# Layer 0's offset convolution as one unshifted product with shifted copies by DMA, in a four-layer pre-activation network

## What was changed

1. Layer 0's offsets. One product of each half image, with no shift and 54 output rows (2 images x 3 outputs x 9 taps), is written to rows of 54 partitions (`tap_rows`): 4 products for both images in place of 36. ScalarE copies them to an image with a border (`rows`), nine DMAs from SBUF to SBUF (`move`) copy each tap's six rows from its shifted start into `pool_v`, ScalarE copies those to tiles (`tap_tiles`), and the eight products of `offsets` now have 54 rows to add. In the steady passes the product stands at hook (0, 3) and `offsets` at (1, 3), where the partial products stood at (0, 2) and (0, 7) and `offsets` at (1, 1).
2. The copies to `strip8` go from GpSimd to ScalarE, and the blocks of the first image use four PSUM banks in turn in place of two.
3. The end of layer 3: the residual of the next layer 0's first image, its statistics and its normalisation come earlier; the pooling's first step stands ahead of the second residual, and the second image's normalisation later.

```diff
+        moved = pool_v[0:ROWS].rearrange("p r c -> p (r c)")
...
+        def block_bank(s, n):
+
+            return (psT[:, n % 2, :], psO0[:, n % 2, :])[n // 2 % 2 if s == 0 else 0]
...
+            def move(j):
+
+                sp.wait_ge(rows_ready.sem, rows_ready.at(j, 1))
+                for k in range(K9):
+                    first = EDGE * (k // 3) + k % 3
+                    sp.dma_start(pool_v[k:k + ROWS - K9 + 1:K9].rearrange("p r c -> p (r c)"), rows[k:k + ROWS - K9 + 1:K9, first:first + H * EDGE])\
+                        .then_inc(moved_landed.sem, 16)
...
+                    move(i + 1)
...
-            def strips(i, s):
-
-                wait_apart(pool, (pooled_ready, pooled_ready.at(i, s + 1)), (q_blkp, q_blkp.at(i, TILES * s)))
-                whole = img[s][:]
-                windows = bass.AP(whole.tensor, whole.offset, [whole.ap[0], [QR, STRIPS * SIDES], [PW, PW], [1, QB]])
-                nc.gpsimd.tensor_copy(strip8[:], windows).then_inc(strip8_ready.sem, 1)
...
+                used = C if n else ROWS
+                table = tab[0:used, T_SEL:T_SEL + m] if n else tab[0:used, T_SUM:T_SUM + m]
                 for t in range(TILES):
-                    last = mm(ps[s][:, 4 + m * t:4 + m * t + m], off_parts[s][:, C * t:C * t + C],
-                              tab[:, T_SEL:T_SEL + m], start=True, stop=True)
+                    last = mm(ps[s][:, 4 + m * t:4 + m * t + m], off_parts[s][0:used, C * t:C * t + C], table,
+                              start=True, stop=True)
...
-                    if o >= 2:
-
-                        pe.wait_ge(q_blk.sem, q_blk.at(i, o - 1))
-                    dst = psT[:, n % 2, :]
+                    turns = 2 if s else 4
+                    if n >= turns:
+
+                        pe.wait_ge(q_blk.sem, q_blk.at(i, o - turns + 1))
+                    dst = block_bank(s, n)
...
-            def start_parts(j, s):
-
-                offset_parts(s, img[s], w0off[:, K9 * s:K9 * s + K9, :])
+            def tap_rows():
+
+                for s in range(2):
+                    for h in range(2):
+                        last = mm(psT[C2 * h:C2 * h + C2, h, :], w0rows[:, s, :],
+                                  img[s][:, PAD + 16 * h:PAD + 16 * h + 16, PAD:PAD + W],
+                                  start=(s == 0), stop=(s == 1), skip_group_check=True)
+                last.then_inc(rows_product.sem, 1)
...
-                            hooks[0, 2] = lambda: next_parts(0)
-                            hooks[0, 7] = lambda: next_parts(1)
-                            hooks[1, 1] = next_offsets
-                            hooks[1, 4] = lambda: start_far(i + 1)
+                            hooks[0, 3] = next_rows
+                            hooks[1, 3] = next_offsets
+                            hooks[1, 6] = lambda: start_far(i + 1)
...
-                fill(24, 33)
+                fill(24, 28)
+                if more:
+                    group_mean(i, "L1A", order)
+                fill(28, 32)
                 pe.wait_ge(l3_wss.sem, l3_wss.at(i, 1))
                 for h in range(2):
                     half(P_GATE + h, h, wss, xc)
-                fill(33, 34)
-                if more:
-                    group_mean(i, "L1A", order)
-                fill(34, 36)
+                fill(32, 36)
...
+            def tap_rows(j):
+
+                act.wait_ge(rows_product.sem, rows_product.at(j, 1))
+                image = rows[:, 0:EDGE * EDGE].rearrange("p (r c) -> p r c", c=EDGE)
+                for h in range(2):
+                    last = copy(image[:, 1 + 16 * h:17 + 16 * h, 1:1 + W],
+                                psT[C2 * h:C2 * h + ROWS, h, :].rearrange("p (r c) -> p r c", c=W))
+                last.then_inc(rows_ready.sem, 1)
+
+            def tap_tiles(j):
+
+                act.wait_ge(moved_landed.sem, moved_landed.at(j, 16 * K9))
+                image = moved.rearrange("p (r c) -> p r c", c=EDGE)
+                for b in range(2):
+                    last = copy(off_parts[0][0:ROWS].rearrange("p (j b r c) -> p j b r c", b=2, j=STRIPS, c=SW)[:, :, b],
+                                image[:, 16 * b:16 * b + 16, 0:W].rearrange("p r (j c) -> p j r c", c=SW))
                 last.then_inc(parts_ready.sem, 1)
...
+            def strips(i, s):
+
+                act.wait_ge(pooled_ready.sem, pooled_ready.at(i, s + 1))
+                act.wait_ge(q_blkp.sem, q_blkp.at(i, TILES * s))
+                whole = img[s][:]
+                windows = bass.AP(whole.tensor, whole.offset, [whole.ap[0], [QR, STRIPS * SIDES], [PW, PW], [1, QB]])
+                copy(strip8[:], windows).then_inc(strip8_ready.sem, 1)
...
                 parts(i, 2)
+                strips(i, 0)
                 for s in range(2):
                     if s:
+                        strips(i, 1)
                         blocks(i, s, range(2))
...
                     normalise(i, "S1", order)
+                    tap_rows(i + 1)
+                    wide(i + 1, 1, i, order)
                 normalise(i, "L2A", order)
                 if more:
-                    parts(i + 1, 0)
-                    wide(i + 1, 1, i, order)
+                    tap_tiles(i + 1)
                     start_masks(i + 1)
...
+                        if v == 1 and h == 0 and more:
+                            residual0(i + 1, 0)
                 own.step(v_.tensor_tensor(st3[:, 4:5], st3[:, 0:1], st3[:, 3:4], ALU.add))
                 own.settle()
                 v_.tensor_scalar(wss, blk64, st3[:, 4:5], 1.0 / N, ALU.mult, ALU.mult).then_inc(l3_wss.sem, 1)
                 if more:
-                    residual0(i + 1, 0)
+                    affine_var(own, "L1A", order)
                 dve.wait_ge(l3_act.sem, l3_act.at(i, P_MEAN + 1))
                 v_.scalar_tensor_tensor(tmp3, at[:], 1.0, xm[:], ALU.mult, ALU.mult, accum_out=st3[:, 1:2])\
                     .then_inc(l3_csum.sem, 1)
                 if more:
-                    affine_var(own, "L1A", order)
+                    affine_scale(own, "L1A", order)
                 dve.wait_ge(l3_act.sem, l3_act.at(i, P_GATE + 1))
                 v_.tensor_tensor(sm, sg, xc[:], ALU.mult).then_inc(l3_maps.sem, 1)
-
-                if more:
-                    affine_scale(own, "L1A", order)
                 dve.wait_ge(l3_csig.sem, l3_csig.at(i, 1))
                 v_.tensor_scalar(wo2, woT[:, :, 1, :], st3[:, 2:3], None, ALU.mult).then_inc(l3_maps.sem, 1)
...
                         .then_inc(y_ready.sem, 1)
...
                 if more:
+                    pool3(own, 0, 0, i, order)
                     residual0(i + 1, 1)
-                    pool3(own, 0, 0, i, order)
-                    pool3(own, 0, 1, i, order)
+                    for part in range(1, 4):
+                        pool3(own, 0, part, i, order)
                     affine_var(own, "L1B", order)
-                    pool3(own, 0, 2, i, order)
-                    affine_scale(own, "L1B", order)
-                    pool3(own, 0, 3, i, order)
                 store_ready(0)
                 if more:
+                    affine_scale(own, "L1B", order)
                     for part in range(4):
                         pool3(own, 1, part, i, order)
                 store_ready(1)
...
+    tab[0:ROWS, T_SUM:T_SUM + 6] = p[0:ROWS, None] // K9 == np.arange(6)
...
+    def tap_rows(w):
+
+        z = np.zeros((C, 2, C2), np.float32)
+        for s in range(2):
+            z[:, s, 3 * K9 * s:3 * K9 * (s + 1)] = w.reshape(3, C, K9).transpose(1, 0, 2).reshape(C, 3 * K9)
+        return z
```

More of the change, by code:

```diff
@@ L53 @@
 C2 = 64
+ROWS = 6 * K9
+EDGE = W + 2
 TAPS = 5
@@ L75 @@
 T_ORG = T_SEL + 32
-T_DUP = T_ORG + 4 * TILES
+T_SUM = T_ORG + 4 * TILES
+T_DUP = T_SUM + 6
 TAB_N = T_DUP + PAIRS * C
@@ L114, in settle, with conv_preact_kernel @@
         self.eng.wait_ge(self.steps.sem, self.steps.at(self.i, self.n))
-def conv_preact_kernel(nc, x_d, ident_d, tab_d, vec_d, offb_d, w0off_d, w0dw_pw_d, w1off_d, w1_d, w2_d, r2_d,
+def conv_preact_kernel(nc, x_d, ident_d, tab_d, vec_d, offb_d, w0rows_d, w0dw_pw_d, w1off_d, w1_d, w2_d, r2_d,
                        win_d, win2T_d, cb1T_d, cb2T_d, kh_d, kv_d, woT_d, out_d):
@@ L137, in conv_preact_kernel @@
         offb = sb("offb", [C, 30])
-        w0off = sb("w0off", [C, 2 * K9, 32])
+        w0rows = sb("w0rows", [C, 2, C2])
+        rows = sb("rows", [ROWS, EDGE * EDGE + 4])
         pwT = sb("pwT", [C, C])
@@ L204, in conv_preact_kernel @@
         psum2 = GTs[:].rearrange("p b q -> p (b q)")
-        u3 = sb("u3", [C, N])
+        u3 = strip8[:].rearrange("p j r c -> p (j r c)")[:, 0:N]
         xc = sb("xc", [C, N])
@@ L237, in conv_preact_kernel @@
         yout_free = signal("yout_free", 2)
+        moved_landed = Signal(sem("moved_landed"), 16 * K9, 0)
         y_stored = [Signal(sem(f"y_stored{s}"), 16, 0) for s in range(2)]
@@ L253, in conv_preact_kernel @@
         strip8_ready = signal("strip8_ready", 2)
```

(48 more changed lines are left out.)

## The program it belongs to

```python
x = x + L0(gn(x))   # om = conv3x3(x, w_off: 3 outputs) + b_off; bilinear sampling at the offsets
                    # om[:,0:2], times sigmoid(om[:,2]); depthwise 3x3, then 1x1
x = x + L1(gn(x))   # avg_pool3, 18 offsets and 9 masks by conv3x3, deformable conv3x3
x = x + L2(gn(x))   # conv3x3 with weights made from `weight` and `r_matrix`
x = x + L3(gn(x))   # 1x1 in; 7-tap depthwise, 5 per-head kernels by tanh, horizontal then vertical
                    # weighted sums `attn`; x_conv branch; two sigmoid gates; 1x1 out
```

```python
om[o, r, c] = b[o] + sum over k in 0..8 and channels i of w_off[o, i, k] * gn(x)[i, r + k//3 - 1, c + k%3 - 1]   # o in 0..2
```

## The kernel as it stood

| what | before |
|---|---|
| median of 3 runs | 1766.04 us (1764.35 to 1767.16) |
| the profiled execution: its own time, its span | 1768.83 us, 1767.0 us |
| PE busy | 1633.1 us, 92% of the span |
| DVE busy, ACT busy, POOL busy | 1158.3, 618.6, 91.6 us |
| PE products of layer 0's offsets (L474, `w0off`), all passes | 76.6 us in 576 records |
| ACT's two copies of their partial sums (128x512 each), one pass | 1.08 us |
| one steady pass (start of L474 on `w1off` at 528.63 us, and again at 738.65 us) | 210.02 us |
| DVE products for layer 1's sampling (L1539, `GTs`), mean of one | 842 ns |
| granted TensorE clock, mean | 0.973 |

### Its profile

One profiled execution on the slowest core, in us unless ns is written; L12 is line 12 of the kernel. 1 busy time (PEld: TensorE's weight loads), 2 busy tenths in 40 slices (PEclk: granted clock), 3 DMA queues, 4 the chain that ended last, 5 costly groups with the idle time before them and its releaser, 6 DMA issues.

```text
span 1767.0 us, 23435 instructions
## 1 busy us (share of the span) xinstructions
PE 1633.1 (92%) x7764; PEld 839.7 (48%) x7764; DVE 1158.3 (66%) x2139; ACT 618.6 (35%) x1034; POOL 91.6 (5%) x92
## 2 busy tenths in 40 slices
PE   3969999899998999899998999989999899989975
PEld 1636453555435554365533745345543555436522
DVE  4368359864688457883497834986458845788356
ACT  2126124442344413353243612434234441334222
POOL 2010000100000000100001000010000100010000
PEclk8989999999999999999999999999999999999988
DMA  3000000100001000000001000010000100000000
GB/s 114 13 13 2 1 1 1 50 1 1 1 1 50 1 1 1 26 25 1 1 1 50 2 1 1 1 50 2 2 0 1 50 1 1 1 12 14 0 0 24
DMA packets 7114, 23.07 MB, mean 13 GB/s; under 512 B 1232, under 2 KB 1808, under 8 KB 6928
## 3 DMA queue, kind: packets, MB, share of 16 engines
q1 hardware_dynamic: 6928, 20.75, 3.1%
HBM read 12.36 MB, written 8.39 MB: 12 GB/s over the span
## 4 chain that ended last, share of the span: by engine, by line
issue 73%; PE 13%; DVE 7%; POOL 4%; ACT 2%; POOLq 0%; DVEq 0%; ACTq 0%
PE psN L474 3%; POOL gst L432 3%; PE psO L501 2%; PE psN L501 1%; PE psN L578 1%; PE psN L699 1%; PE psO L699 1%; DVE pool_v L1339 1%; POOL strip L440 1%; PE psM L586 1%; PE psO L474 1%; ACT xq L914 1%; PE psN L831 1%; DVE samp L1614 1%; DVE yout L1690 1%
## 5 line engine op out<-in xcount | busy, mean ns | idle before, releaser
L501 PE MATMUL psN<-xn,w 128*128 128x512 f32 x576 | 277.1, 604 | 0.9 <-DVE yout L1361 0.9
L501 PE MATMUL psO<-samp,w 128*128 128x512 f32 x576 | 272.0, 604 | 0.0
L1096 ACT ACTIVATE samp<-psN,vec 128x512 f32<-128x512 f32 x160 | 110.0, 688 | 129.9 <-PE psN L831 129.9
L1269 DVE COPY xblk<-psN 120x256 f32<-120x256 f32 x128 | 54.3, 424 | 144.5 <-PE psN L543 144.5
L501 PEld LDWEIGHTS psO<-samp,w 128*128 128x128 f32 x576 | 100.7, 190 | 98.0 <-issue 91.5
L914 ACT ACTIVATE samp<-psN 128x576 f32<-128x576 f32 x192 | 117.9, 677 | 60.6 <-PE psN L611 60.6
L501 PEld LDWEIGHTS psN<-xn,w 128*128 128x128 f32 x576 | 98.8, 189 | 81.8 <-issue 81.4
L936 ACT ACTIVATE xn<-x,gst 128x1024 f32<-128x1024 f32 x32 | 40.2, 1257 | 268.3 <-DVE gst L1214 268.3
L699 PE MATMUL psN<-img,w 128*128 128x512 f32 x288 | 133.4, 609 | 0.0
L699 PE MATMUL psO<-img,w 128*128 128x512 f32 x288 | 133.0, 603 | 0.0
L611 PE MATMUL psN<-GQt,xq 64*128 64x144 f32 x1536 | 122.5, 297 | 9.3 <-ACT samp L914 7.5
(11 more groups left out here) (152 smaller groups left out, 2410.7 us busy)
## 6 DMA issues: line engine op xcount, KB each, us to landing
xin<-in_x SPq DMA_DIRECT2D x16, 512.0 KB, 3.4
out<-yout SPq DMA_DIRECT2D x16, 512.0 KB, 3.7
w<-in_w SPq DMA_DIRECT2D x2, 576.0 KB, 5.2
samp<-in_r SPq DMA_DIRECT2D x1, 576.0 KB, 6.7
tab<-in_tab SPq DMA_DIRECT2D x1, 510.0 KB, 5.0
kh_w<-in_kh SPq DMA_DIRECT2D x1, 320.0 KB, 5.8
kv_w<-in_kv SPq DMA_DIRECT2D x1, 320.0 KB, 5.9
w0off<-in_w0off SPq DMA_DIRECT2D x1, 288.0 KB, 5.0
```

The costliest lines, as they stand in the source:

```text
L501: last = mm(dst[:, h, :], wgt[:, k, :], rhs(h, k), start=(k == 0), stop=(k == K9 - 1))
L1096: nc.scalar.activation(out, bank(m)[0:out.shape[0]], fn, **kw).then_inc(l3_act.sem, 1)
L1269: v_.tensor_copy(xblk[b][:].rearrange("p h c -> p (h c)"), psT[0:BLK, 1, 0:2 * C])\
```

## Measured

The edit saved 2.7% of the run time.

| what | before | changed |
|---|---|---|
| median | 1766.60 us (1764.35 to 1769.85, 4 runs) | 1718.35 us (1715.04 to 1723.52, 4 runs) |
| ratio, with its 95% interval | | 0.9728 (0.9699 to 0.9758) |
| the profiled execution: its own time, its span | 1768.83, 1767.0 us | 1719.42, 1717.6 us |
| PE, DVE, ACT, POOL busy | 1633.1, 1158.3, 618.6, 91.6 us | 1591.8, 1141.4, 659.3, 50.2 us |
| granted TensorE clock, mean | 0.973 | 0.958 |

The kernel is 48 us faster; 63 us were forecast, with 1703 us as the likeliest time and 1683 to 1732 us as the range.

What follows compares the result with a forecast made beforehand. TensorE, busy for 92% of the span, was taken as the bound. 5.3 us at the offsets and 3.7 at the turn, together 9 us over seven turns, is 63 us: 1766 minus 63 is 1703 us, between 1683 and 1732.

Steps and rivals of the forecast that it cites:

- two terms of the sum: Gains in each pass: 5.3 us left at layer 0's offsets, 3.7 us at the turn of the pass.
- the turn of the pass: Where TensorE waits 1.18, 1.98 and 2.02 us for VectorE between passes; a gain of 3.7 us a pass was counted.
- removed products are worth their full length: Layer 1's second convolution, where TensorE doesn't wait: 9.3 us of partial products become 1.98 us, removing about 7.3 us a pass.
- TensorE would wait 2 us for the moved rows: At the summing products: copies and nine DMAs take 10 us, the nine products between the hooks cover about 8.
- the wait costs only itself: At the summing products: a wait of 2 us is subtracted from 7.3, so 5.3 us are left.
- a far longer wait: Nine DMAs land slowly, some 2 us each; TensorE waits 18 us or more, clock falls: about 1800 us; slower 0.04.
- the turn would give 3.7 us a pass: Turn of the pass: first two waits removed, VectorE early for the sampling, four banks shorten the transposes' waits; 3.7 us.
- GpSimd's copies hold up VectorE: At the turn, strip copies delay VectorE: one product, 0.84 us in the mean, lasted 2.41 us beside one.
- start and last pass add little: Outside the seven turns, the kernel's start and last pass add little to the gain of 63 us.

## Review

### Why the prediction was right, and which terms were off

The direction and the range held: 1703 us was forecast in a range of 1683 to 1732 us, and 1718 us was measured. The size of the gain was 48 us, not 63, and two terms of the sum were wrong in opposite directions: over seven passes the offsets gave 22 us less than forecast and the turn of the pass 10 us more. That the time lies so far inside the range is in part luck: with the turn as forecast it would have been some 1728 us.

**The main cause.** TensorE's program sets the time of a pass (it is busy for 92% of the span before and 93% after), and the change takes work and waits out of it at two places. The larger is the turn of the pass: with the strips on ScalarE, four banks and the new order at layer 3's end, but the offsets as before, the kernel took 1731.6 us (ratio 0.979), 35 us less: TensorE waits less for VectorE, 3.7 us a pass, and layer 1's sampling behind it takes 1.4 us less. The smaller is layer 0's offsets: their new way alone on the kernel before gave 1752.2 us (ratio 0.992), 15 us less. They add up to 50 us, and both together gave 48.

**That removed products are worth their full length: right.** In the changed kernel with the summing products (the eight that add the 54 rows up) moved three products of layer 1 later, where TensorE waits for nothing ahead of them and runs at full clock, the stretch from layer 1's second convolution to layer 2's first product takes 20.18 us in place of 27.30: 7.1 us a pass, where 7.3 us was forecast from the rows of the old partial products and of four products of the new form.

**That TensorE would wait 2 us for the moved rows: right, but by two errors that cancel.** It waited 1.92 us. Issuing was put at 4 us and landing at 3: the nine DMAs take 6.37 us on SyncE's queue, 0.71 us each (0.5 was read from two large loads), and 1.2 us later the data was used. The two copies took 1.20 and 1.15 us and the products between covered 8.2 us, as forecast. With five DMAs issued by SyncE and four by ScalarE the issuing took 3.8 us, the wait fell to 0.83 us and the kernel took 1703.4 us. The wait fell by less than the issuing, as ScalarE issued ahead of its other copies and came last itself. The Trainium skill says in "DMA: Bandwidth & Descriptors", section "Rules for kernel authors", that spreading DMAs over the issuing engines adds no bandwidth and saves only sequencer issue time; here the saved issue time was what counted, and the trace agrees.

**That the wait costs only itself: wrong.** This is the step that failed. The prediction subtracted 2 us of waiting from 7.3 and kept 5.3 us a pass; the lower clock after idling stood only in the case of a far longer wait. What was measured, a pass in the mean of seven:

```
removed from TensorE                             7.1 us
wait for the moved rows                         -1.9
slow products behind the wait                   -2.6
next stretch, 10.21 us in place of 9.90         -0.3
left, from the starts in the timeline            2.2   (to rounding; 5.3 forecast)
```

The slow products are the granted clock. After the 1.92 us of idling and the small summing products, the profile grants 0.66 of full speed over the next 5 us (part of it at 1.2 GHz in place of 2.4), and six records of 512 columns take 4.4 us and more in place of 2.8. In the changed kernel it happened behind all seven waits, at a cost of 1.7 us in three passes and 3.3 us in four. With two useless products put into the wait the kernel got 13 us faster, 1705.1 us, and five passes of seven had no slow record. With the summing products three products later, and so no wait ahead of them, none had, and it took 1697.2 us. The Trainium skill puts it in "TensorE: Matmul & The Clock Gate", section "What's actually happening", that TensorE's default is the throttled state and that activity releases it; the runs agree, as work without any use bought time here.

**That the turn would give 3.7 us a pass: too low, it gave 5.1 us.** The two stretches around the turn fell from 32.52 to 29.67 us and from 35.19 to 32.90 us. The waits that were named got shorter: 1.18 us before layer 3's output products went entirely, 1.98 us before layer 1's first offset product to 0.53, and the wait before the doubling of layer 1's offsets (the products on `om`) from 2.02 to 1.01 in the one pass that was read, from 1.49 to 0.81 in the mean of seven. Up to the doubling the pass got 3.7 us shorter, which is all that the forecast had for the turn: 3.2 us of it were the first two waits, and 0.5 us was left for the third, the freed VectorE and the four banks together. From the doubling to layer 1's first convolution the pass got another 1.4 us shorter (25.39 to 23.95 us). With the strips back on GpSimd and the banks kept, that part took 25.40 us: the 1.4 us need the strips on ScalarE, and the banks alone gave nothing. Whether they need the four banks too stays open, as no run had the strips on ScalarE with two banks.

**That GpSimd's copies hold up VectorE: right, and worth 1.4 us a pass.** Before, one of VectorE's products for layer 1's sampling took 1.85 to 2.66 us in each pass beside a strip copy (the median is 0.76); after, none of 128 took more than 0.76 us. With the strip copies put back on GpSimd one product in each pass again took 2.12 to 2.68 us, and the way to layer 1's first convolution got longer by 1.4 us. The kernel then took 1722.5 us, too close to 1718.4 for the totals alone to show it, because that execution had 1.4 us a pass less of slow products elsewhere. The Trainium skill notes in "GPSIMD Engine Reference", section "1. Specifications", that GpSimd shares its SBUF interfaces with VectorE, with contention when VectorE's instruction has two SBUF inputs; this product has two, and the trace agrees.

**That start and last pass add little: right.** The start was equal within 0.1 us although its chain of offsets was 4 us longer (the offsets were ready at 36.5 and not 32.5 us), since TensorE then started its first sampling only 0.6 us later and made that up. The last pass was 2.1 us longer, with much the same waits and a lower granted clock (0.89 and 0.93). The loss is at its end: from layer 3's first output product the kernel takes 14.3 us at a granted clock of 0.74, where it took 11.6 us at 1.00. It goes with the turn's part of the change: with that part alone the end took 14.2 us at 0.74, with the offsets' part alone 11.5 us at 1.00. Why the clock was lower there stays open.

### What to carry to other kernels

Where TensorE is the bound, price a new wait in its program as the wait plus what the lower clock adds behind it: here 1.9 us of waiting cost 4.5 us. Before accepting such a wait, move the consumer a few products later, even if that costs something elsewhere (the two hooks moved here would have made a gain of 48 us into one of 70), and count small DMAs by their issuing, one after another on one queue.

When two kernels differ by less than the clock scatters, compare them stretch by stretch over all passes: the means of stretches without a wait agree to 0.02 us, and a part that moved shows there although the totals overlap.

### What was not expected of the hardware

- The cost behind the wait comes in steps. The summing products with the 12 records behind them took 7.36 us without it, and otherwise 9.05 or 10.67 us, in every kernel of the offsets' new way whose hooks were left where they were. Which of them a pass got varied between passes of identical work. It may be what spreads the changed kernel's four executions over 8.5 us (3.8 us for the kernel without slow products there), but only one execution of each was traced.
- A short wait is no protection. Behind a wait of 1.92 us and the summing products 17 of 21 passes had slow products (three executions), behind 0.83 us seven of seven, behind 0.2 us two of seven, and without a wait none of seven. A wait of such a length by itself did less: behind the 1.4 us that TensorE waits just ahead of layer 0's sampling when the summing products come later, no pass of seven had a slow one, and of the seven waits of 1.98 to 2.07 us before layer 1's first offset product one was followed by slow products in the kernel before (6.3 us in place of 4.6) and four with the offsets' part alone. So a wait alone lowered the clock in fewer passes, and the small summing products seem to count beside it; no run varied them with the wait kept.
- Nine DMAs of 25.5 KB within SBUF took 0.71 us each to issue, where the load of `tab` (513 KB) at the kernel's start took 0.43 us. No run varied what makes the difference.
